# The last chunk's outputs made as rows in one PSUM bank, and the final norms shared among three engines

## What was changed

In the last chunk the outputs are not made transposed and not added to the accumulator. For each tile of tokens TensorE now first transposes the accumulator of the 15 chunks before into a bank, and then adds the last chunk's three products to the same bank, with the hidden layer as stationary and the second weights (512 columns) as moving operand: 21 instructions an image. The banks take turns by images, so image 2 waits for ScalarE to have read image 0, and image 3 for image 1. VectorE makes the statistics of all four images from the banks, those of images 0 and 1 between the hidden layers. Image 0 is scaled and shifted by ScalarE from the bank and multiplied by the gain and added by GpSimd; for images 1 and 2 VectorE subtracts the mean and multiplies by the gain in the bank, ScalarE scales into SBUF and GpSimd adds; image 3 is VectorE's alone. ScalarE's copies, sums and squares of rows are gone. Long runs of removed lines are cut here:

```diff
-        def turned_bank(b, t):
-            return (NT * b + t) % 2 if b < B - 2 else ((2, 3, 0), (4, 5, 6))[b - B + 2][t]
+        def rows_bank(b, t):
+            return ((0, 1, 4), (5, 6, 7))[b % 2][t]
         def merged(c, k, part):
...
                     load_h2(b)
                 for b in range(B):
                     for t, (at, n) in enumerate(TILES):
-                        sp.wait_ge(*((y_ready, NT * b + t + 1) if b < B - 2 else (last_ready, NT * (b - B + 2) + t + 1)))
+                        sp.wait_ge(*((y_ready, NT * b + t + 1) if b < LATE else (last_ready, t + 1)))
                         sp.dma_start(out[b, at:at + n, :], h2[b][0:n, t, :]).then_inc(y_out[b % 2], 16)
                 for k in range(2):
...
                                               hid[:, (B * c + b) % HIDDEN_SLOTS, hk, :], start=(n == 0 and c > 0), stop=(n == 2))
                         m.then_inc(ff2_mm, 1)
-                def turn_rows(b):
...
+                def output_rows(b):
+
+                    c = CHUNKS - 1
+                    pe.wait_ge(low, first_unit(c) + units(c))
+                    pe.wait_ge(pool_low, B * (c - 1) + b + 1)
+                    pe.wait_ge(hid_low, B * c + b + 1)
+
+                    pe.wait_ge(added, 2 * (B * (c - 1) + b) + 2)
+                    slot = (B * c + b) % HIDDEN_SLOTS
                     for t, (at, n) in enumerate(TILES):
-                        if turned_bank(b, t) < 2 and NT * b + t >= 2:
-
-                            pe.wait_ge(turned, min(NT * b + t, NT * (B - 2)) - 1)
+                        if b == 0 and t == 2:
+
+                            pe.wait_ge(added, 2 * (B * c - 1) + 1)
+                        if b == 1 and t == 0:
+                            pe.wait_ge(added, 2 * B * c)
+                        if b == 2:
+
+                            pe.wait_ge(scaled, t + 1)
+                        if b == 3:
+                            pe.wait_ge(scaled, NT + t + 1)
+                        bank = ps[0:n, rows_bank(b, t), :]
                         for dc in range(DC):
-                            m = pe.transpose(ps[0:n, turned_bank(b, t), dc * P:(dc + 1) * P],
-                                             acc[:, b, dc, at:at + n], ident[:])
-                        m.then_inc(accT_mm, 1)
+                            pe.matmul(ps[0:n, rows_bank(b, t), dc * P:(dc + 1) * P], acc[:, b, dc, at:at + n], ident[:],
+                                      start=(dc == 0), stop=False, is_transpose=True, skip_group_check=True)
+                        for k, (wk, hk) in enumerate(PARTS):
+                            m = pe.matmul(bank, hid[:, slot, hk, at:at + n], w2[c % 2][:, wk, b, :],
+                                          start=False, stop=(k == 2), skip_group_check=True)
+                        m.then_inc(rows_mm, 1)
                 gate_products()
...
                             hidden_units(c + 1, 0)
                         for k in AFTER[b] if more else ():
                             merge(c + 1, k)
-                        outputs(c, b)
-                        if not more and b:
-                            turn_rows(b - 1)
-                turn_rows(B - 1)
+                        if more:
+                            outputs(c, b)
+                        else:
+                            output_rows(b)
             @block.scalar
             def _(act):
...
                     act.wait_ge(relu_done, turn + 1)
                     if turn >= HIDDEN_SLOTS:
-                        act.wait_ge(ff2_mm, 2 * (turn - HIDDEN_SLOTS) + 2)
+                        before = turn - HIDDEN_SLOTS - B * (CHUNKS - 1)
+                        act.wait_ge(*((rows_mm, NT * before + NT) if before >= 0 else (ff2_mm, 2 * (turn - HIDDEN_SLOTS) + 2)))
                     nc.scalar.copy(hid[:, turn % HIDDEN_SLOTS, 0, :], ps[:, hidden_bank(b), 0:SE]).then_inc(hid_high, 1)
                 def pool_high_part(c, b):
...
                         act.wait_ge(ff2_mm, 2 * (B * (c - 2) + b) + 2)
                     nc.scalar.copy(w2[c % 2][:, 0, b, W2_D:], sums[c % 2][:, b]).then_inc(pool_high, 1)
-                def copy_rows(b):
+                def root_of_variance(b):
+                    act.wait_ge(moments_ready, b + 1)
+                    nc.scalar.activation(std[b][:], moments[b][:, :, 1], ACT.Sqrt, bias=epsilon[:]).then_inc(std_ready, 1)
+
+                def normalise_rows(b):
+                    act.wait_ge(rstd_ready, b + 1)
                     for t, (at, n) in enumerate(TILES):
-                        act.wait_ge(accT_mm, NT * b + t + 1)
...
+                        nc.scalar.activation(y[b][0:n, t, :], ps[0:n, rows_bank(b, t), :], ACT.Identity,
+                                             bias=shifts[0:n, t:t + 1], scale=rstd[b][0:n, t:t + 1]).then_inc(scaled, 1)
+
+                def scale_rows(b):
+                    act.wait_ge(rstd_ready, b + 1)
                     for t, (at, n) in enumerate(TILES):
-                        nc.scalar.activation(unused[t][0:n], y[b][0:n, t, :], ACT.Square,
...
+                        act.wait_ge(gained, NT * (b - 1) + t + 1)
+                        nc.scalar.activation(y[b][0:n, t, :], ps[0:n, rows_bank(b, t), :], ACT.Copy,
                                              scale=rstd[b][0:n, t:t + 1]).then_inc(scaled, 1)
-
...
                 made = 0
...
                             pool_high_part(*sum_of)
                         make_products(before + rest)
                         if not more and b == 1:
-                            copy_rows(0)
...
+                            root_of_variance(0)
+                            normalise_rows(0)
+                root_of_variance(1)
+                scale_rows(1)
                 root_of_variance(2)
-                root_of_variance(1)
-                normalise_rows(1)
+                scale_rows(2)
                 root_of_variance(3)
             @block.gpsimd
...
                 for m in range(ADDS * (CHUNKS - 1)):
                     add_products(m)
-                for b in range(B - 2):
+                for b in range(LATE):
                     pool.wait_ge(h2_ld[b], 16 * NT)
                     for t, (at, n) in enumerate(TILES):
                         pool.wait_ge(scaled, NT * b + t + 1)
                         if b == 0:
                             nc.gpsimd.tensor_tensor(y[b][0:n, t, :], y[b][0:n, t, :], norm_gain[0:n, :], ALU.mult).then_inc(multiplied, 1)
                             pool.wait_ge(multiplied, t + 1)
-                        else:
-                            pool.wait_ge(multiplied_late, t + 1)
                         nc.gpsimd.tensor_tensor(h2[b][0:n, t, :], h2[b][0:n, t, :], y[b][0:n, t, :],
                                                 ALU.add).then_inc(y_ready, 1)
             @block.vector
             def _(dve):
                 mine = Chain(dve, ff_dve)
-                for k in range(2):
+                for k in range(B):
                     mine.done(dve.memset(moments[k][:], 0.0))
-                for k in range(B - 2):
-                    mine.done(dve.memset(row_sums[k][:], 0.0))
-                    mine.done(dve.memset(squares[k][:], 0.0))
+                mine.done(dve.memset(zeros[:], 0.0))
+                mine.done(dve.memset(epsilon[:], LN_EPS))
                 def make_gates():
...
                     dve.tensor_tensor(w2[c % 2][:, 1, b, W2_D:], sums[c % 2][:, b],
                                       w2[c % 2][:, 0, b, W2_D:].bitcast(F32), ALU.subtract).then_inc(pool_low, 1)
-                def rows_of(b, t, n):
...
+                def statistics(b):
+                    for t, (at, n) in enumerate(TILES):
+                        dve.wait_ge(rows_mm, NT * b + t + 1)
+                        mine.done(dve.bn_stats(stats[b][0:n, t, :], ps[0:n, rows_bank(b, t), :]))
+                    mine.settle()
+                    for t, (at, n) in enumerate(TILES):
+                        aggregate = dve.bn_aggr(moments[b][0:n, t, :], stats[b][0:n, t, :])
+                        if t < NT - 1:
+                            mine.done(aggregate)
+                        else:
+                            aggregate.then_inc(moments_ready, 1)
+                    mine.settle()
+                    dve.wait_ge(moments_ready, b + 1)
                 def shift(b):
+                    mine.done(dve.tensor_tensor(centres[:], zeros[:], moments[b][:, :, 0], ALU.subtract))
                     dve.wait_ge(std_ready, b + 1)
                     mine.done(dve.reciprocal(rstd[b][:], std[b][:]))
                     mine.settle()
-                    dve.tensor_tensor(shifts[b][:], centres[b][:], rstd[b][:], ALU.mult).then_inc(shifted, 1)
-
-                def statistics(b):
+                    dve.tensor_tensor(shifts[:], centres[:], rstd[b][:], ALU.mult).then_inc(rstd_ready, 1)
+
+                def invert(b):
+                    dve.wait_ge(std_ready, b + 1)
```

(95 more changed lines are left out.)

## The program it belongs to

```python
W1m = W1 + einsum('be,efd->bfd', g, tv_W1)
W2m = W2 + einsum('be,edf->bdf', g, tv_W2)
...
h1 = relu(einsum('bsd,bfd->bsf', x, W1m) + b1m[:, None, :])
out = einsum('bsf,bdf->bsd', h1, W2m) + b2m[:, None, :]
res = x + out
mu, var = res.mean(-1, keepdims=True), res.var(-1, keepdims=True)
return h + ((res - mu) * rsqrt(var + LN_EPS) * lng + lnb)
```

## Where the time went without the edit

| what | number |
| --- | --- |
| times measured | 721.1, 738.12, 769.2 us |
| the profiled execution's own time | 722.45 us |
| its span, slowest core (all 8: 712.4 to 720.7) | 720.7 us |
| TensorE / VectorE / ScalarE / GpSimd busy | 94% / 70% / 62% / 47% |
| TensorE busy from 691 to 697, 697 to 707, 707 to 721 us | 5.66, 2.80, 0.00 us |
| VectorE busy in the same three stretches | 2.38, 8.63, 10.06 us |
| GpSimd busy in the same three stretches | 0.00, 6.43, 5.51 us |

### Its profile

How to read it: one execution, slowest core, us unless ns; L and a number is a source line. 1 busy time by engine, 2 the same in 40 slices (tenths; PEclk the granted TensorE clock), 3 DMA queues, 4 the chain that set the end, 5 groups by cost and what they waited for, 6 DMA issues and landing times.

```text
span 720.7 us, 13138 instructions; the slowest of 8 cores (712.4 to 720.7 us)
## 1 busy us (share of the span) xinstructions
PE 676.7 (94%) x4750; PEld 618.1 (86%) x4750; DVE 506.5 (70%) x927; ACT 449.0 (62%) x1069; POOL 342.0 (47%) x263
## 2 busy tenths in 40 slices
PE   8978899999999899899999999999999999999980
PEld 4757778877877677899999999999999999999970
DVE  3794775366357456143788899888998889888767
ACT  3456551872476373134678787888878787887562
POOL 2432301402020201005677877878788787878315
PEclk9988999999999899857999999999999999999995
DMA  8900004000100350445846755576556865585103
GB/s 202 277 22 1 1 1 137 0 1 32 72 1 0 117 178 1 129 178 149 292 130 221 247 200 188 169 251 233 174 192 193 260 216 181 166 261 152 48 16 124
DMA packets 25218, 97.54 MB, mean 135 GB/s; under 512 B 3250, under 2 KB 3378, under 8 KB 21826
## 3 DMA queue, kind: packets, MB, share of 16 engines
q1 hardware_dynamic: 25122, 96.67, 42.3%
q10 hardware_dynamic: 32, 0.03, 0.0%
HBM read 89.98 MB, written 6.72 MB: 134 GB/s over the span
## 4 chain that ended last, share of the span: by engine, by line
PE 52%; DVE 2%; DMA 2%; issue 1%; ACT 1%; SPq 0%; DVEq 0%
PE ps L1164 24%; PE ps L1177 13%; PE ps L1198 13%; DMA base<-shared_W 2%; DVE out_stats L1510 1%; PE ps L1227 0%; DVE tv_pool L1520 0%; SPq L1075 0%; DVE tv L1527 0%; PE ps L1214 0%; ACT sums L1294 0%; PE ps L1196 0%; DVE products L1534 0%; ACT tv_pool L1282 0%; DVE tv L1534 0%
## 5 line engine op out<-in xcount | busy, mean ns | idle before, releaser
L1379 POOL TENSOR_TENSOR sums<-sums,products 128x512 f32<-128x512 f32 x210 | 273.5, 1329 | 110.9 <-ACT products L1323 97.8
L1164 PE MATMUL ps<-gates,tv 128*128 128x64 f32 x1536 | 192.2, 281 | 0.5 <-DVE ge L1413 0.3
L1164 PEld LDWEIGHTS ps<-gates,tv 128*128 128x128 f32 x1536 | 191.3, 201 | 1.2 <-issue 0.8
L1323 ACT ACTIVATE products<-tv_pool,pool_gates 128x256 f32<-128x256 f32 x420 | 187.6, 505 | 0.3 <-POOL sums L1379 0.3
L1253 ACT CAST w<-ps 128x512 fp32r<-128x512 f32 x98 | 57.4, 586 | 101.2 <-DVE ps L1440 98.9
L1198 PE MATMUL ps<-hid,w 128*128 128x274 f32 x768 | 112.7, 293 | 0.0
L1198 PEld LDWEIGHTS ps<-hid,w 128*128 128x128 f32 x768 | 102.2, 190 | 0.0
L1445 DVE TENSOR_TENSOR w<-ps,w 128x512 fp32r<-128x512 f32 x98 | 67.3, 687 | 24.0 <-ACT w L1253 23.2
L1463 DVE TENSOR_TENSOR acc<-ps,acc 128x546 f32<-128x546 f32 x120 | 83.4, 716 | 0.1
L327 POOL TENSOR_TENSOR h<-h,norm_bias 98x512 f32<-98x512 f32 (+1 forms) x12 | 15.0, 1280 | 136.9 <-DVE rows L783 136.9
L1440 DVE TENSOR_TENSOR ps<-ps,base 128x512 f32<-128x512 f32 x98 | 67.6, 689 | 16.5 <-PE ps L1164 16.2
(11 more groups left out here) (172 smaller groups left out, 941.7 us busy)
## 6 DMA issues: line engine op xcount, KB each, us to landing
tv<-tv_W SPq DMA_DIRECT2D x90, 512.0 KB, 6.9
tv_pool<-tv_W_pool SPq DMA_DIRECT2D x16, 1024.0 KB, 6.4
base<-shared_W SPq DMA_DIRECT2D x16, 512.0 KB, 6.2
x_scratch<-xT SPq DMA_DIRECT2D x2, 1096.0 KB, 6.3
x<-x_scratch SPq DMA_DIRECT2D x2, 1096.0 KB, 14.4
v<-w_qkv SPq DMA_DIRECT2D x2, 1024.0 KB, 19.0
tv<-tv_W SPq DMA_DIRECT2D x1, 2048.0 KB, 12.3
raw_patches<-x SPq DMA_DIRECT2D x3, 588.0 KB
```

Source lines behind the costliest of these rows:

```text
L1164: m = pe.matmul(in_bank(c, k)[:, :, n * STRIPE:(n + 1) * STRIPE], lhs, gates[:], start=True, stop=True)
L1323: nc.scalar.activation(products[:, n // 2 % PRODUCTS, k], tv_pool[tc % 2][:, e], ACT.Copy, scale=pool_gates[:, 2 * pair + k, e:e + 1]).the ...
L1379: nc.gpsimd.tensor_tensor(total, total, products[:, m % PRODUCTS], ALU.add).then_inc(pooled, 1)
```

## A guess before measuring

TensorE paces up to the fourth image's outputs, then VectorE: 697.8 us plus 10.7 gives 708.5, plus 3.6 of stores about 712, some 8.5 less; from the profiled 722.45 us, 714 us was predicted, range 708 to 727.

## Measured

Faster: a run takes 1.3% less time than it did.

The changed kernel took 712.53 us (711.51 to 713.56) beside 721.1 to 722.45 us for the kernel before; the ratio is 0.9868, with a 95% interval of 0.9846 to 0.9891, so 1.3% or about 9.5 us less. Two more executions of the kernel before, 738.12 and 769.2 us, fell in a slower state of the chip and are not compared.

The account below looks back on a forecast made before the run.

Parts of the forecast that it names:

- The sum: Whole kernel: the span would end at about 712 us, some 8.5 us less, with the same 3.6 us of stores.
- TensorE's term: Last chunk's rows on TensorE: 0.24 us per 512-column product, 3.5 us an image, where outputs and turning took about 2.9.
- The strongest way to a slower kernel: Last chunk's rows: 36 products sharing banks with full-precision transposes cost 0.72 us more each, 26 us, so about 738 us.
- The step that failed: Kernel's end: VectorE starts image 2's statistics after that image's rows, about 697.8 us, and has 10.7 us left, ending at 708.5.
- the terms from 697.8 us on: VectorE's end: statistics and gains of images 2 and 3, inverse, scale and add, given as 10.7 us, ending at 708.5.
- GpSimd's additions: Image 2 at the end: ScalarE scales from 702.2 at 0.8 us a tile, three 1.45 us additions end near 708, just hidden.
- The milder fear: Kernel's end: GpSimd slows against VectorE, worth 1 to 3 us.
- The stores: After VectorE's last instruction: the same 3.6 us of stores as before.

## Review

### Why the prediction was right, and where its steps were off

The end of the kernel is cut in three here: TensorE's stretch, from image 0's last outputs to the last hidden layer; VectorE's stretch, from there to VectorE's last instruction; and the stores. The numbers are medians of the 8 cores unless said otherwise.

- **The main cause.** The change takes work and waiting out of VectorE's queue behind the last hidden layer: VectorE's stretch falls from 23.45 to 12.95 us, for 1.95 us more of TensorE before it. On the slowest core 2.45 of the 10.49 us were idle time, most of it spent waiting for ScalarE's copies and squares; 2.8 were additions into the accumulator, 2.1 the last operation on image 2, 1.2 the cheaper gain of image 1, and the rest small operations. That VectorE's queue sets the end of the changed kernel was shown by loading it and by loading TensorE: three more VectorE operations for image 2, taken from ScalarE and GpSimd, lengthened its stretch by 2.18 us, while 2.61 us more of TensorE work in image 3's rows moved its end by only 0.45.
- **Both halves of the change are needed.** The rows made in the bank, with the norms of before, measured 1.0014 of the time before [0.9999, 1.0029], and the shared norms, with outputs still added and turned, 0.9972 [0.9954, 0.999]; together 0.9868. With rows alone the VectorE statistics still wait for 2.12 us of squares on ScalarE. With norms alone VectorE keeps 2.7 us of additions and 2.2 us of statistics behind the last hidden layer, and takes 4.61 us in place of 2.04 for the gain of image 1, whose rows lie in SBUF. The version with the norms alone is one way to write it, with copies in SBUF; whether another would keep more of the gain was not tried.
- **The sum.** Forecast were 8.5 us less; the three stretches give 8.35 on the slowest core and 8.2 by the medians, and the ratio about 9.5 [7.9, 11.1]. The rest, about 1 us, is inside that interval. It lies upstream, where the cores of one execution start these stretches as much as 8.2 us apart; it is taken for scatter, and no run tested that.
- **TensorE's term** was a product of 512 columns estimated at 0.24 us by columns, 3.5 us an image. From image 0's first rows at 683.42 to the next hidden layer at 686.83 the trace has 3.41 us; less 0.45 for each tile's four transposes, that is about 0.23 a product. The strongest way to a slower kernel, products at a quarter of the speed beside full-precision transposes in one bank, does not happen: the granted clock is 1.00, the upper of the two levels (2.4 GHz), through that stretch, and tiles of four transposes and three products follow every 1.14 us.
- **The step that failed** is what starts VectorE's last run. The prediction let VectorE begin the statistics of image 2 when that image's rows are done (697.8 us), with nothing left over from before. In the trace the run starts from the last hidden layer: VectorE idles 1.50 us until ScalarE has made its high part, makes the low part until 694.93, and the gain of image 1 follows at once. It turns to image 2 at 696.89 without a wait; the last product of image 2's rows ends at 696.83, and VectorE needs that third tile only 1.3 us later. The size came out close by luck: the gain of image 1, which the forecast did not count behind the hidden layer, ends at about the time for which the rows were forecast. Counted from image 0's first rows, that is 13.5 us (measured) beside 13.6 (forecast), and VectorE's end 24.5 beside 24.3.
- **Two small slips in its sums** change nothing: the terms from 697.8 us on add up to 10.6 us and not 10.7, and GpSimd's additions (702.2, 0.8, three times 1.45) to 707.4 us and not 708.
- **GpSimd** was forecast to be just hidden, its additions at 1.45 us each. They took 1.24 (3.71/3) and ended at 706.90, 1 us ahead of VectorE. The milder fear, that GpSimd and VectorE slow each other, did not come true in the changed kernel, where VectorE reads its rows from banks; it did with the norms alone changed and the rows in SBUF, for 2.5 us.
- **The stores** were taken as a fixed 3.6 us. They take 3.51 us before and 3.89 after, where GpSimd's last tile of image 2 is done 1.0 us ahead of VectorE's last of image 3. With image 2 finished on VectorE, earlier, they take 3.02. A small term, but not fixed.

### What to carry to other kernels

Cut the end of a kernel at events that both versions have, and give each stretch to the engine that fills it: here two stretches repeat to 0.03 us on 8 cores, while whole times differ by several microseconds. When one engine's queue closes the kernel, count what stands in it behind the last event that it must wait for; work taken out of it counted nearly in full here (three operations moved its end by 2.18 us and the kernel's by 1.3), and work put on other engines is free only up to their slack. Removing operations from that queue brings nothing if its first remaining one waits for somebody else: with the outputs made as rows and the norms left alone, the additions were gone, the statistics still waited for ScalarE's squares, and the time stayed at 1.0014 of that before.

### What the runs showed of the hardware that was not expected

**VectorE and GpSimd on SBUF.** In the kernel before, VectorE multiplied three tiles of rows in SBUF by a gain in SBUF. The first began while a GpSimd operation was running and took 1.00 us; the second began while GpSimd was idle and took 0.68 (0.84 is the mean of the two); the third and smaller one ran beside GpSimd's addition and took 1.74. The subtraction and multiplication of rows in a bank took 0.74 to 0.75 us, also beside GpSimd (groups between 706 and 709.5 us; busy, mean ns, idle before):

```profile
L1520 DVE TENSOR_TENSOR tv_pool<-tv_pool,norm_gain 77x512 f32<-77x512 f32 x1 | 1.7, 1741 | 0.0
L1520 DVE TENSOR_TENSOR tv_pool<-tv_pool,norm_gain 98x512 f32<-98x512 f32 x2 | 1.6, 838 | 0.0
L1527 DVE SCALAR_TENSOR_TENSOR tv<-ps,out_moments,norm_gain 98x512 f32<-98x512 f32 x2 | 1.4, 746 | 0.0
```

With the norms alone changed, the three operations on rows in SBUF took 4.61 us beside GpSimd, and in the changed kernel the same three on rows in banks took 2.04 us beside GpSimd. SBUF by itself is not slower: at the end of the kernel before, with GpSimd idle, operations of that kind with both inputs in SBUF took 0.74 us each (group after 715 us):

```profile
L1534 DVE SCALAR_TENSOR_TENSOR products<-tv,out_rstd,products 98x512 f32<-98x512 f32 x2 | 1.4, 737 | 0.0
```

The Trainium skill, page "SBUF — State Buffer", section "Who interferes with whom", says that a VectorE instruction with two inputs in SBUF contends with a GpSimd instruction that reads SBUF, and that with at most one such input (outside its two-port modes) it does not. The traces here agree: 1.54 us a tile with two inputs in SBUF against 0.69 with one in a bank, both beside GpSimd.

**The last stores.** The time from VectorE's last instruction to the end of the span went with how much was still being stored in it: 3.81 us at 180 GB/s (0.69 MB) in the changed kernel, 3.61 us at 149 GB/s (0.54 MB) before, and, with image 2 finished on VectorE, this (windows):

```profile
714.12:717.00 2.88, 0.00 (x0) 0.00 (x0) 0.01 (x1) 0.00 (x0) 0.00 (x0) 0.50 0.45 152
```

That is 0.44 MB. The medians of the 8 cores go the same way in most runs: 3.02 us for about 0.44 MB (image 2 on VectorE), 3.23 for 0.49 (more transposes for image 1), 3.51 for 0.54 (before), 3.66 for 0.59 (more transposes for image 3) and 3.89 for 0.69 (changed). The norms alone do not fit: 0.66 MB took 3.83 to 4.54 us, by the core. That the bytes are the cause was not tried by a run of its own.
